# Edge sums of a graph layer: 16-node windows per tile against 128-node segments of eight tiles

## The diff under test

Eight tiles (two groups) form a segment j, whose edges are taken to lie in the 128 nodes from 60 j - 32 on. The one-hot of a tile is now 128 x 128 with nodes as columns. TensorE takes it as the stationary operand and multiplies it by the tile's messages, 512 features wide, and accumulates all eight tiles of a segment in one bank; the messages are given as a high and a low part, so there are two products per tile. GpSimd makes both parts. Once in two groups VectorE copies the bank to SBUF, TensorE turns it back with four transposes, and VectorE adds it to 128 columns of `aggt`, at a start known from the loop counter. One operation makes the one-hots of a group, and one the row comparisons (`window_rows`). The sums are taken one step later than before, and the loop has two more steps. The new buffers need room: `U2` and `SG` now lie in the memory of `x1`, which is stored to DRAM in `node_products` and loaded again in `node_mlp` between W3 and W4; the additions of beta to `x1` come after all of GpSimd's splits. Some small operations in `node_products` test whether all edges fit their segments. A few semaphores are shared in the first layer.

```diff
+SEG = 2 * TG
+SEG_STEP = 60
+SEG_PAD = 32
+AGG = SEG_STEP * (T // SEG - 1) + P
...
+    u_hi = sbuf(st, "u_hi", [P, TG, D], F32R)
+    u_lo = sbuf(st, "u_lo", [P, TG, D], F32R)
+    one = sbuf(st, "one", [P, 2, TG, P], F32R)
+    SG = x1_cells[:, 2 * TG, :]
-    U2 = sbuf(st, "U2", [P, 2, GF])
+    U2 = x1_cells[:, 0:2 * TG, :].rearrange("p (s k) f -> p s (k f)", s=2)
-    one = sbuf(st, "one", [P, 2, TG, WN])
...
# TensorE
-        def window_products(s, k):
+        def sum_products(i, d, k):
+            t = tile(i, d, k)
+            first = grp(0, d) % 2 == 0 and k == 0
+            last = grp(0, d) % 2 == 1 and k == TG - 1
+            if k == 0:
+                eng.wait_ge(one_at, grp(i, d) + 1)
+            eng.wait_ge(u_lo_at, t + 1)
+            if first:
+                wait(eng, seg_sb, segment(i, d))
+            eng.matmul(pg[:, 0, :], one[:, d % 2, k, :], u_hi[:, k, :], start=first, stop=False)
+            eng.matmul(pg[:, 0, :], one[:, d % 2, k, :], u_lo[:, k, :], start=False, stop=last)\
+                .then_inc(sum_mm, 1)
+
+        def turn_back(done):
             for c in range(KC):
-                mm = eng.matmul(pg[:, k % 2, c * WN:(c + 1) * WN], U2[:, s, k * D + c * P:k * D + (c + 1) * P],
-                                one[:, s, k, :], start=True, stop=True)
-            return mm
+                mm = eng.transpose(pg[:, 1, c * P:(c + 1) * P], SG[:, c * P:(c + 1) * P], ident[:, :])
+            mm.then_inc(done, 1)
...
         def step(i, d, j):
             if there(j, 0):
                 hidden_products(i, d, 1)
-            if there(j, -2):
-                sum_products(i, d - 2, 0)
-                sum_products(i, d - 2, 1)
+            if there(j, -4) and d % 2 == 1:
+                segment_back(i, d - 4)
             if there(j, 3):
                 edge_products(i, d + 3, 0)
             if there(j, 0):
                 hidden_products(i, d, 2)
-            if there(j, -2):
-                sum_products(i, d - 2, 2)
+            if there(j, -3):
+                sum_products(i, d - 3, 0)
+                sum_products(i, d - 3, 1)
...
             if there(j, 0):
                 hidden_products(i, d, 3)
-            if there(j, -2):
-                sum_products(i, d - 2, 3)
+            if there(j, -3):
+                sum_products(i, d - 3, 2)
+                sum_products(i, d - 3, 3)
...
# ScalarE
         def sigmoid_2(i, d):
             eng.wait_ge(z2_at, tile(i, d, TG))
-            wait(eng, sum_mm, tile(i, d - 1, 0))
+            wait(eng, u_lo_at, tile(i, d - 1, 0))
...
# VectorE
-            for k in range(TG):
-                cols = slice(k * P, (k + 1) * P)
-                op = eng.tensor_scalar(ea_n[hot, s, cols], dst_b[hot, s, cols],
-                                       win_node[hot, bass.ds(tile(i, d, k), 1)], None,
-                                       ALU.is_equal)
-            op.then_inc(hot_at, 1)
+            by_k = "p (k e) -> p k e"
+            nodes = win_node[hot, bass.ds(tile(i, d, 0), TG)]
+            eng.tensor_tensor(ea_n[hot, s, :].rearrange(by_k, k=TG),
+                              dst_b[hot, s, :].rearrange(by_k, k=TG),
+                              nodes.unsqueeze(2).to_broadcast([2 * WN, TG, P]), ALU.is_equal)\
+                .then_inc(hot_at, 1)
...
-            for k in range(TG):
-                t = tile(i, d, k)
-                eng.tensor_scalar(one[:, d % 2, k, :], iota[:, :], dst_rel[:, bass.ds(t, 1)],
-                                  None, ALU.is_equal).then_inc(one_at, 1)
+            rel = seg_rel[:, bass.ds(tile(i, d, 0), TG)]
+            eng.tensor_tensor(one[:, d % 2, :, :], iota_e[:, :].unsqueeze(1).to_broadcast([P, TG, P]),
+                              rel.unsqueeze(2).to_broadcast([P, TG, P]), ALU.is_equal)\
+                .then_inc(one_at, 1)
+
+        def segment_out(i, d):
+            eng.wait_ge(sum_mm, tile(i, d, TG))
+            wait(eng, seg_t, segment(i, d))
+            eng.tensor_copy(SG[:, :], pg[:, 0, :]).then_inc(seg_sb, 1)
+
+        def segment_add(i, d):
+            eng.wait_ge(seg_t, segment(i, d) + 1)
+            add_columns(bass.ds(segment(i, d) * SEG_STEP, P)).then_inc(seg_at, 1)
...
# GpSimd
+        def message_parts(i, d, k):
+            t = tile(i, d, k)
+            wait(eng, sum_mm, tile(i, d - 1, k) + 1)
+            if k == 0:
+                eng.wait_ge(msg, grp(i, d) + 1)
+            eng.tensor_copy(u_hi[:, k, :], U2[:, d % 2, k * D:(k + 1) * D]).then_inc(u_hi_at, 1)
+            eng.wait_ge(u_hi_at, t + 1)
+            eng.tensor_tensor(u_lo[:, k, :], U2[:, d % 2, k * D:(k + 1) * D],
+                              u_hi[:, k, :].bitcast(F32), ALU.subtract).then_inc(u_lo_at, 1)
+
         def step(i, d):
             rows_of_edges(i, d)
             left_sides(i, d + 1)
+            if d >= 5 and not general:
+                for k in range(TG):
+                    message_parts(i, d - 5, k)
...
# node_mlp, SyncE, after the four loads of W3
+            for t in range(0, NT, 2):
+                for own in NP_CUTS:
+                    eng.dma_start(x1[own, t:t + 2, :], x1_v[own, t:t + 2, :]).then_inc(x1_back, 16)
             eng.wait_ge(w_lo_at, 2)
             eng.dma_start(raw[:, 0:KC, :], w4.rearrange("(c p) n -> p c n", p=P)).then_inc(w4_in, 16)
```

More of the change, by code:

```diff
@@ L83, in gnn_kernel @@
     h0_v = h0_rows.rearrange(by_tile, p=NP)
+    x1_rows = nc.dram_tensor("x1_rows", [N, D], F32, kind="Internal").ap()
+    x1_v = x1_rows.rearrange(by_tile, p=NP)
     xa_v = xa_rows.rearrange(by_tile, p=NP)
@@ L363, in _ @@
             with eng.Else():
-                gathers(eng, w_mm, WINDOWS)
+                gathers(eng, mm_done, WINDOWS)
             eng.wait_ge(bias_in, 32)
@@ L463, in _ @@
                             n = (ROWS * i + q) * WINDOWS + w
[L464 to L467, removed]
+                            eng.wait_ge(s_at, ROWS + n + 1)
+                            eng.wait_ge(added, n + 1)
+                            products(eng, q, 0).then_inc(mm_done, 1)
+                eng.wait_ge(mm_done, T * WINDOWS)
             eng.sem_inc(l0_mm, 1)
@@ L647, in _ @@
                             eng.wait_ge(w_node, n + t + 1)
-                            build_s(eng, t, q, node[:, :]).then_inc(w_s, 1)
-                            eng.wait_ge(w_s, n + 1)
+                            build_s(eng, t, q, node[:, :]).then_inc(s_at, 1)
+                            eng.wait_ge(s_at, ROWS + n + 1)
                             eng.tensor_scalar(node[:, :], node[:, :], -float(WN), None, ALU.add)\
                                 .then_inc(w_node, 1)
-                            eng.wait_ge(w_mm, n + 1)
-                            add_to_g(eng, w * WN, 0).then_inc(w_add, 1)
-                eng.wait_ge(w_add, T * WINDOWS + 1)
+                            eng.wait_ge(mm_done, n + 1)
+                            add_to_g(eng, w * WN, 0).then_inc(added, 1)
+                eng.wait_ge(added, T * WINDOWS + 1)
                 eng.sem_inc(coef_free, 1)
@@ L681, in node_products @@
 def node_products(nc, st, sbuf, psum, sem, x1, h1, h1t, aggt, edge_weights, ident, w1, b1, w2, b2,
-                  xa_v, xb_v, xb_parts):
-    w2_hi, w2_lo, wc_hi, wx, b2b = edge_weights
+                  xa_v, xb_v, xb_parts, x1_v, dst_idx, wide, wide_e):
+    w2_hi, w2_lo, wc_hi, wx, b2b, iota_e, seg_rel = edge_weights
+    seg_off = sbuf(st, "seg_off", [P, T])
+    seg_far = sbuf(st, "seg_far", [P, 4])
+    seg_wide = sbuf(st, "seg_wide", [1, 2])
+    seg_made = sem(st, "seg_made")
+    seg_at = sem(st, "seg_at")
+    seg_t = sem(st, "seg_t")
     CH = 2 * KC
@@ L819, in _ @@
                 rows_of(t)
+                if t == 1:
+                    eng.wait_ge(seg_made, 2)
+                    eng.tensor_tensor(seg_rel[:, :], dst_idx[:, :], seg_off[:, :], ALU.subtract)\
+                        .then_inc(seg_at, 1)
+                    eng.wait_ge(seg_at, 1)
+                    eng.tensor_scalar(seg_off[:, :], seg_rel[:, :], -(P - 1) / 2, None, ALU.add)\
+                        .then_inc(seg_at, 1)
+                    eng.memset(seg_far[:, :], 0.0).then_inc(seg_at, 1)
+                    eng.wait_ge(seg_at, 3)
+                    eng.tensor_tensor(seg_off[:, :], seg_off[:, :], seg_off[:, :], ALU.mult)\
+                        .then_inc(seg_at, 1)
+                    eng.wait_ge(seg_at, 4)
+                    eng.reduce_max(seg_far[:, 0:1], seg_off[:, 0:FULL], axis=AX_X).then_inc(seg_at, 1)
+                    eng.reduce_max(seg_far[0:max(REST, 1), 1:2], seg_off[0:max(REST, 1), T - 1:T]
+                                   if REST == 0 else seg_off[0:REST, FULL:FULL + 1], axis=AX_X)\
+                        .then_inc(seg_at, 1)
+                    eng.wait_ge(seg_at, 6)
+                    eng.reduce_max(seg_far[:, 2:3], seg_far[:, 0:2], axis=AX_X).then_inc(seg_at, 1)
+                if t == 3:
+                    eng.wait_ge(seg_t, 1)
```

(113 more changed lines are left out.)

67 lines of the change are left out of this document (35 added, 32 removed).

## What the kernel has to compute

```python
def mish(x):
    return x * jnp.tanh(jax.nn.softplus(x))
h = jnp.maximum(_layernorm(x), 0.0)                  # x after the first layer
edge_feat = jnp.concatenate([h[src], h[dst], edge_attr], axis=-1)     # [E, 512 + 512 + 64]
m = mish(mish(edge_feat @ W1 + b1) @ W2 + b2)                         # [E, 512]
agg = jax.ops.segment_sum(m, dst, num_segments=1250)                  # [1250, 512]
u = mish(jnp.concatenate([h, agg], axis=-1) @ W3 + b3)
y = h + u @ W4 + b4
x = x + layernorm(y) * gamma + beta
```

## Baseline

| stretch | from to (us) | PE busy | ACT busy | DVE busy | POOL busy |
|---|---|---|---|---|---|
| whole span | 0 to 1522.1 | 90% | 58% | 66% | 33% |
| inside the edge stage | 900 to 1000 | 100.00 us | 88.70 us | 79.50 us | 32.58 us |
| end of the edge stage, weights of the node network loading | 1360 to 1400 | 21.46 us | 14.28 us | 11.97 us | 2.27 us |
| node network | 1400 to 1440 | 37.06 us | 22.54 us | 15.58 us | 23.89 us |

### Its profile

One profiled execution on the slowest core, in us unless ns is written; L12 is line 12 of the kernel. 1 busy time (PEld: TensorE's weight loads), 2 busy tenths in 40 slices (PEclk: granted clock), 3 DMA queues, 4 the chain that ended last, 5 costly groups with the idle time before them and its releaser, 6 DMA issues. The chain is left out here.

```text
span 1522.1 us, 23572 instructions
## 1 busy us (share of the span) xinstructions
PE 1371.9 (90%) x7408; PEld 1148.3 (75%) x7408; DVE 1008.7 (66%) x1851; ACT 878.8 (58%) x777; POOL 496.3 (33%) x517
## 2 busy tenths in 40 slices
PE   4888888999998794899999999999999999995994
PEld 2777776777776572788888888888888888884773
DVE  7777776444444763677777777777777777752346
ACT  8100000333332323788888888888888888883551
POOL 2677775310000005333333333333333333202520
PEclk9999999999999795999999999999999999995997
DMA  5677775222221545333333333323333323203002
GB/s 147 184 206 206 205 219 171 63 79 73 77 77 49 166 127 152 95 88 94 86 88 89 96 93 97 86 86 89 86 93 87 88 86 92 55 1 111 0 1 67
DMA packets 65612, 154.40 MB, mean 101 GB/s; under 512 B 12874, under 2 KB 13426, under 8 KB 65562
## 3 DMA queue, kind: packets, MB, share of 16 engines
q0 software_dynamic: 26880, 88.10, 20.3%
q1 hardware_dynamic: 37586, 64.50, 14.8%
q10 hardware_dynamic: 1096, 1.20, 0.3%
HBM read 140.89 MB, written 12.87 MB: 101 GB/s over the span
## 5 line engine op out<-in xcount | busy, mean ns | idle before, releaser
L1306 POOL DMA_INDIRECT X<-xa_rows,src_idx x168 | 162.1, 965 | 543.0 <-DVE U L1187 424.2
L1026 PE MATMUL pz<-w_hi,h_hi 128*128 128x512 f32 x672 | 272.2, 405 | 0.0
L1026 PE MATMUL pz<-w_hi,h_lo 128*128 128x512 f32 x672 | 263.5, 392 | 0.0
L1026 PE MATMUL pz<-w_lo,h_hi 128*128 128x512 f32 x672 | 262.6, 391 | 0.0
L411 ACT ACTIVATE wb_hi<-coef 128x512 fp32r<-128x512 f32 x64 | 40.5, 633 | 355.2 <-PEq L468 210.2
L292 PE MATMUL l_ps<-S,rows 128*128 128x128 f32 x1344 | 186.3, 286 | 31.1 <-DMA rows<-h_rows,src_idx 15.9
L292 PEld LDWEIGHTS l_ps<-S,rows 128*128 128x128 f32 x1344 | 163.8, 194 | 53.5 <-issue 43.5
L1187 DVE TENSOR_TENSOR U<-U,X 128x2048 f32<-128x2048 f32 x84 | 191.8, 2284 | 6.9 <-ACT U L1115 6.2
L1033 PEld LDWEIGHTS pg<-one,U 128*128 128x128 f32 x1344 | 173.8, 198 | 17.1 <-DVE U L1187 6.5
L286 POOL DMA_INDIRECT rows<-h_rows,src_idx x168 | 163.1, 971 | 58.3 <-PE l_ps L292 32.5
L1033 PE MATMUL pg<-one,U 128*128 128x16 f32 x1344 | 164.8, 260 | 6.3 <-DVE U L1187 6.3
(11 more groups left out here) (165 smaller groups left out, 2349.1 us busy)
## 6 DMA issues: line engine op xcount, KB each, us to landing
coef<-in_bases SPq DMA_DIRECT2D x64, 256.0 KB, 2.6
ea<-in_edge_attr SPq DMA_DIRECT2D x84, 128.0 KB, 2.7
wx<-xb_parts SPq DMA_DIRECT2D x168, 64.0 KB, 1.8
xb_parts<-parts_b SPq DMA_DIRECT2D x10, 448.0 KB
rows<-h_rows,src_idx POOLq DMA_INDIRECT x168, 3.7
dst_b<-in_dst_e SPq DMA_DIRECT2D x42, 64.0 KB, 2.4
X<-xa_rows,src_idx POOLq DMA_INDIRECT x168, 3.7
x<-in_x SPq DMA_DIRECT2D x5, 448.0 KB
```

Source lines behind the costliest of these rows:

```text
L1026: mm = eng.matmul(pz2[:, k % 2, :], part[:, k % 2, c * P:(c + 1) * P], w[:, c, :], start=(n == 0), stop=(n == 3 * KC - 1))
L1306: eng.indirect_dma_start(X[:, s, k * D:(k + 1) * D], None, xa_rows, bass.IndirectOffsetOnAxis(ap=src_idx[:, t:t + 1], axis=0))\
```

## On the chip

Slower: a run takes 7.0% more time than it did.

The changed kernel takes 1628.85 us (median of six runs, 1626.32 to 1638.33) against 1524.24 us: a ratio of 1.0701, with a 95% interval of 1.0672 to 1.073. It is 104.6 us slower. The profiled execution is the longest of the six (1638.33 us) and has a span of 1636.5 us, 114.4 us more than the profiled execution of the kernel before.

The account below looks back on a forecast made before the run. The prediction took TensorE to set the edge stage's pace, its floor falling to 16.85 us and the period to near 17.1 us per group. 40 us gained less 13 given back made 27 us: 1496 us predicted, range 1478 to 1515.

Parts of the forecast that it names:

- its own sum of 27 us: Whole kernel: 40 us gained in the edge stage less 13 given back, with 2 to 3 us of doubt per part.
- TensorE's floor falls from 18.05 to 16.85 us per group: Edge stage: 3.24 us of window matmuls removed, 1.84 us of products and 0.21 of transposes added, about 1.2 us less.
- GpSimd comes to 13.5 us, with 3 us to spare: Edge stage, per group: four copies and four subtractions add 7.6 us to 5.9; about 3 us spare before results are needed.
- its way to a slower kernel: Edge stage: GpSimd's parts run longer beside VectorE, delaying gathers and sigmoids; 18.8 us per group, 1569 us; slower: chance 0.07.
- VectorE loses 3 us of small operations and gains 2: Edge stage, per group: VectorE, busy for 14.4 us before, loses about 3 us of small operations and gains about 2.
- ScalarE nearly full, 0.25 us of coupling loss, 17.1 us: Edge stage: ScalarE at 16.0 us is nearly full beside TensorE's 16.85, so some coupling loss and a period near 17.1 us.
- the expected 40 us: Edge stage: gain from the shorter period, 42 x 0.95 = 40 us.
- The second sigmoid's wait, for which 3 us were thought to be in hand: Edge stage: GpSimd's parts follow the gathers, with about 3 us to spare before the sums and second sigmoid need them.
- Given back at the ends, 13 us: Pipeline's end and node network: about 5 us for the longer end and some 8 us for later first results.
- 8 us had been put down to W4's load behind x1: Node network: 2.56 MB of x1 go ahead of W4, moving the first results from 1412 us by some 8 us.
- where 5 were expected: End of the edge pipeline: two more steps, parts, copy, turn and add make it about 5 us longer.

## Review

### Why the prediction was wrong

The prediction was 1496 us, 28 us faster (its own sum of 27 us gives 1497); the kernel takes 1628.85 us, 104.6 us slower. The main cause of that is that GpSimd's new copies and subtractions can't run at the same time as VectorE's operations whose operands all lie in SBUF. Added alone to the old kernel, on constant data and with nobody waiting for their results, those GpSimd operations took it from 1524.9 to 1624.7 us. And when, in the changed kernel without its turn-back, VectorE's large products took their second factor from PSUM, with the same work on both engines, the time fell from 1629.65 us (one run) to 1564.25 us.

- **TensorE's floor falls from 18.05 to 16.85 us per group: nearly right.** With VectorE's large products reading PSUM and its one-hots made later, behind the product for the first layer, TensorE was busy for 16.9 us per group at full clock; with the two transposes per group that were left out there (0.2 us) that is 17.1 us, an estimate. In the changed kernel it is busy for 18.0 us (521.7 us in 29 groups), as its clock has a mean of 0.96, and idle for 2.7 us. That makes the 20.7 us of a group: 18.2 before, 1.1 less work, 0.9 by the lower clock, 2.7 idle. The prediction had no term for the clock.
- **GpSimd comes to 13.5 us, with 3 us to spare: wrong, and the step that cost most.** The durations were taken from rows in which GpSimd hardly met VectorE's operations on SBUF (in one group of the old kernel GpSimd's last operation ended at 914.92 us, and VectorE's next such operation began at 917.38). Beside them the copy took 1240 ns on average and not 626, the subtraction 1566 and not 1280, and GpSimd was busy for 17.3 us per group (501.3 us in 29 groups). One group's work there, gathers first, took from 987.39 to 1007.33 us, 19.9 us; the next took 17.5. The prediction did name the mechanism, as its way to a slower kernel, with a period of 18.8 us and 1569 us, but gave slower a chance of only 0.07 and left VectorE's side of it out. The period was 20.7 us.
- **VectorE loses 3 us of small operations and gains 2: right for these, but its products grew.** By the same mechanism the message product went from 2283 to 3067 ns and the hidden product to 2494 ns, so VectorE was busy for 15.1 us per group and not 13.4 (14.4 less 1). In the old kernel with the parts added the small one-hots went from 239 to 597 ns each.
- **ScalarE nearly full, 0.25 us of coupling loss, 17.1 us: wrong without any contention too.** The coupling was guessed and not followed. There is a ring of waits: VectorE's hidden product (the one for the first layer) frees a buffer, GpSimd gathers the next rows into it, and VectorE adds to these rows and works in order down to its next hidden product. In the run that came nearest to TensorE's floor (products from PSUM, one-hots later) this ring took 8.4 + 9.2 = 17.6 us, and that was its period. The change put the one-hots (0.7 us at least) inside that ring. When the products read PSUM, the one-hots inside the ring took 1.63 us beside GpSimd, and moving them out took the kernel from 1564.25 to 1517.25 us. Without any contention the changed order could hardly have come below about 18 us per group: an estimate, 17.6 + 0.7, less the 0.3 us by which the row comparisons in that ring still ran long (0.96 us, and 0.68 where they met nothing). The kernel before had 18.2, so the expected 40 us weren't there.
- **The second sigmoid's wait, for which 3 us were thought to be in hand: a secondary cost.** ScalarE waited 91 of 600 us for the message parts. Four message buffers in place of two took that wait away and 21.5 us of the time (1607.36 us), and then GpSimd itself was nearly full.
- **Given back at the ends, 13 us: nearly right.** The node network takes 8.5 us longer from its first product (1397.35 to 1522.1 before, 1503.27 to 1636.5 after); 8 us had been put down to W4's load behind x1. VectorE's wait for W4's high part went from 4.7 to 13.1 us. From the end of VectorE's last addition on second-layer products to the node network's first product it was 32.6 us (from 1364.72) and is 40.4 (from 1462.89), 7.8 us more where 5 were expected. The other 96.5 of the edge stage's 104.3 us are its longer period.

VectorE's timeline of the changed kernel at the start of the node network shows the wait for W4's high part, and the first results right behind it:

```profile
1523.16 2.29 DVE L1753 TENSOR_TENSOR w_lo<-raw,w_hi 128x2048 fp32r<-128x2048 f32 x1 [13.09 <-ACT w_hi L1667]
1525.37 1.28 DVE L1762 TENSOR_TENSOR Z<-p,rows 125x512 f32<-125x512 f32 x2
```

Open stays how the 65 us (factor from PSUM), 47 us (one-hots later) and 21.5 us (four buffers) add up in the changed kernel itself: there its one-hots took 677 ns and met no subtraction, and their later place was tried only with the factor from PSUM. With that factor, four buffers in place of two gained nothing (1563.48 against 1564.25 us).

### What to carry to other kernels

That GpSimd is idle doesn't make work moved to it free: if the work reads SBUF, set its time against VectorE's operations with two SBUF operands, and add the blocked time to both engines. Here 7.6 us of GpSimd work per group made a period of 18.2 us 2.8 us longer even when nobody used the result, and more than half of that came as TensorE's lower clock behind short waits. Before trusting a floor from busy times, walk each ring of buffers once (who frees, who fills, who works in order until the next free): here, with the factor from PSUM and the one-hots outside, it was full at 17.6 us while ScalarE and TensorE were busy for 15.7 and 16.9. An operation made cheaper by merging can cost more if it is put inside such a ring.

### What the runs showed of the hardware

- GpSimd and VectorE took turns by whole instructions: a copy of 0.62 us took 2.68, a product of 2.28 us took 3.37. VectorE's sums with one operand in PSUM were not touched: 681 ns before and after. With one factor in PSUM the product took 2280 ns beside the same GpSimd work.
- Small VectorE operations with a single tensor input (their other operand is one number per partition, also in SBUF) suffer too: comparisons of 128 x 16 went from 239 to 597 ns and of 32 x 128 from 274 to 520 ns beside GpSimd's parts. The Trainium skill, "SBUF — State Buffer", section "Who interferes with whom", counts `tensor_scalar` among the operations that can enter a 2-port mode and then contend. The longer durations agree; no run here shows the mode itself.
- TensorE's clock did not follow its idle share alone. In the old kernel with spare parts it was busy for 570 of 600 us and the granted clock had a mean of 0.93, with 0.57 in a stretch of 4 us: it stood still for 1.18 us before 918.12 us, was busy again, and had 0.50, the lower of its two levels (1.2 GHz), from 921 to 923 us. With the products reading PSUM it was busy for 547 of 600 us and had 1.00.
